# Statistics ahead of products with a, and Q's halves turned by DMA instead of TensorE

### What is the reference?

```python
xn = _layernorm(x)                      # (1250, 1024)
# graph attention
h = xn @ W                              # 1024 x 1024
al = h @ a_l; ar = h @ a_r
e = exp(-leaky_relu(al[src] + ar[dst]))
...
# linear attention, 16 heads of 64
q, k, v = split(xn @ w_qkv.T)
q = softmax(q, axis=-1)                 # over the 64 features of a head
k = softmax(k, axis=-2)                 # over the nodes
context = einsum('bhnd,bhne->bhde', k, v)
attn = einsum('bhnd,bhde->bhne', q, context)
out = attn @ w_proj.T + b_proj
```

### Which lines change?

In the first half of x @ W, VectorE takes the statistics of tile t + 2, then the low halves of tile t + 1, then the scale of tile t + 2, then the products of tile t - 1 with a, which had followed the eviction of their own tile. The statistics of tile 1 come ahead of the first weight conversions, and ScalarE evicts the high halves of tile 0 before it normalises tile 1.

In the Q stage TensorE's transposes go. ScalarE writes the high half of the softmax, VectorE the low half, both untransposed in SBUF (`q_hl`, two buffers each), and ScalarE issues one transposing DMA for each half into `qt`. ScalarE takes the high half before the exponential of the next tile, VectorE the low half between its subtraction and its sum. The mix waits at its start for all tiles but the last two, and at tile 8 for those. ScalarE's loop over the Q tiles is written out in full, and TensorE's over the mix has three tiles outside of the loop.

```diff
+        q_hl = [[at(f"q_hl{u}{p}", 180 + 2 * u + p, [P, HALF], F16) for p in range(2)] for u in range(2)]
...
                 if g == 0:
                     ln_deviation(1, 1)
+                    xt_high(0, 0)
                     ln_norm(1, 1)
-                    xt_high(0, 0)
...
-            def q_turn(qh, t, u):
-                act.wait_ge(q_mm, NT * qh + t + 1)
-                act.activation(qt[0][:, 4 * qh:4 * qh + 4, ds(t * P, P)], ps[:, 6 + u, :].rearrange("p (k n) -> p k n", k=4),
-                               ACT.Copy, scale=Q_UP).then_inc(q_hi, 1)
+            def q_high(qh, t, u, n):
+
+                act.wait_ge(q_norm, NT * qh + t + 1)
+                if n is not None:
+                    act.wait_ge(qt_ld[u], 32 * n)
+                act.activation(q_hl[u][0][:, :], q_s[u][:, :], ACT.Copy, scale=Q_UP).then_inc(q_hi, 1)
+                act.wait_ge(q_hi, NT * qh + t + 1)
+                act.dma_start_transpose(qt[0][:, 4 * qh:4 * qh + 4, ds(t * P, P)], q_hl[u][0][:, :]).then_inc(qt_ld[u], 16)
+
+            def q_low_turn(qh, t, u):
+                act.wait_ge(q_lo, NT * qh + t + 1)
+                act.dma_start_transpose(qt[1][:, 4 * qh:4 * qh + 4, ds(t * P, P)], q_hl[u][1][:, :]).then_inc(qt_ld[u], 16)
...
+                    done = (qh, t - 1, 1 - u) if not (isinstance(t, int) and t == 0) else (0, NT - 1, 1) if qh else None
+                    if done:
+                        q_high(*done, before(*((qh, t, i) if not (isinstance(t, int) and t == 0) else (0, NT, None))))
                     act.wait_ge(g_free, G_BASE[J_Q + qh] + t + 3)
                     act.activation(q_s[u][:, :], q_s[u][:, :], ACT.Exp, scale=1.0 / (X_UP * W_UP)).then_inc(q_exp, 1)
-                    if not (isinstance(t, int) and t == 0):
-                        q_turn(qh, t - 1, 1 - u)
-                    elif qh == 1:
-                        q_turn(0, NT - 1, 1)
+                    if done:
+                        q_low_turn(*done)
...
-            def q_turn(g, u):
-
-                pe.wait_ge(q_norm, g + 1)
-                pe.wait_ge(qt_done, g + 1)
-                for k in range(4):
-                    mm = pe.transpose(ps[:, 6 + u, k * P:(k + 1) * P], q_s[u][:, k * P:(k + 1) * P], ident[:, :])
-                mm.then_inc(q_mm, 1)
...
             pe.wait_ge(m_done, 2 * KD + 2)
+            for u in range(2):
+                pe.wait_ge(qt_ld[u], 32 * (NT - 1))
...
-                if isinstance(t, int) and t == NT - 1:
-                    pe.wait_ge(qt_done, 2 * NT + 2)
+                if isinstance(t, int) and t >= NT - 2:
+                    pe.wait_ge(qt_ld[u], 32 * NT)
...
+            def al_of(half, t, u):
+
+                dve.wait_ge(g_hi, G_BASE[half] + t + 1)
+                dve.wait_ge(g_free, G_BASE[half] + t + 2)
+                for q in range(2):
+                    ins = dve.scalar_tensor_tensor(junk[q][:, :], ps[:, 4 + u, :], 1.0 / (X_UP * W_UP), a_b[:, q, half * HALF:(half + 1) * HALF],
+                                                   ALU.mult, ALU.mult, accum_out=al_part[:, q, half, ds(t, 1)])
+                ins.then_inc(g_free, 1)
...
-                    if half == 0 and not (isinstance(t, int) and t > NT - 3):
-                        ln_stats(t + 2, u, turns(t, u, i, s) + 1)
-                        ln_scale(t + 2, u)
-                    if half == 0 and not (isinstance(t, int) and t == NT - 1):
-                        xt_low(t + 1, 1 - u)
+                    if half == 0:
+                        ahead = not (isinstance(t, int) and t > NT - 3)
+                        if ahead:
+                            ln_stats(t + 2, u, turns(t, u, i, s) + 1)
+                        if not (isinstance(t, int) and t == NT - 1):
+                            xt_low(t + 1, 1 - u)
+                        if ahead:
+                            ln_scale(t + 2, u)
+                        if not (isinstance(t, int) and t == 0):
+                            al_of(0, t - 1, 1 - u)
...
             ln_stats(0, 0, 1)
             ln_scale(0, 0)
+            ln_stats(1, 1, 1)
...
                 if g == 0:
-                    ln_stats(1, 1, 1)
                     ln_scale(1, 1)
                     xt_low(0, 0)
             dve.wait_ge(a_ld, 32)
             tiles(dve, h_low(0), 3)
+            al_of(0, NT - 1, 1)
...
+            def q_low(qh, t, u):
                 dve.wait_ge(q_hi, NT * qh + t + 1)
-                dve.scalar_tensor_tensor(qt[1][o], ps[:, 6 + u, :].rearrange("p (k n) -> p k n", k=4), Q_UP, qt[0][o],
-                                         ALU.mult, ALU.subtract).then_inc(qt_done, 1)
+                dve.scalar_tensor_tensor(q_hl[u][1][:, :], q_s[u][:, :], Q_UP, q_hl[u][0][:, :], ALU.mult, ALU.subtract).then_inc(q_lo, 1)
...
                     dve.tensor_tensor(s3, q3, qred[:, u, 0, :].to_broadcast([P, 8, 64]), ALU.subtract).then_inc(g_free, 1)
+                    if not (isinstance(t, int) and t == 0):
+                        q_low(qh, t - 1, 1 - u)
+                    elif qh == 1:
+                        q_low(0, NT - 1, 1)
                     dve.wait_ge(q_exp, NT * qh + t + 1)
```

More of the change, by code:

```diff
@@ L243, in build @@
         ctx_mm = sem("ctx_mm"); ctx_hi = sem("ctx_hi"); ctx_done = sem("ctx_done")
-        q_exp = sem("q_exp"); q_norm = sem("q_norm"); q_mm = sem("q_mm"); q_hi = sem("q_hi"); qt_done = sem("qt_done")
+        q_exp = sem("q_exp"); q_norm = sem("q_norm"); q_hi = sem("q_hi"); q_lo = sem("q_lo"); qt_ld = [sem(f"qt_ld{u}") for u in range(2)]
         dve_q = sem("dve_q")
@@ L792, in _, with before @@
                 act.wait_ge(x1_st[u], 16 * NT // 2)
-            def q_turn(qh, t, u):
-                act.wait_ge(q_mm, NT * qh + t + 1)
-                act.activation(qt[0][:, 4 * qh:4 * qh + 4, ds(t * P, P)], ps[:, 6 + u, :].rearrange("p (k n) -> p k n", k=4),
-                               ACT.Copy, scale=Q_UP).then_inc(q_hi, 1)
+            def q_high(qh, t, u, n):
[8 more added lines that the diff above has]
+                act.dma_start_transpose(qt[1][:, 4 * qh:4 * qh + 4, ds(t * P, P)], q_hl[u][1][:, :]).then_inc(qt_ld[u], 16)
+            def before(qh, t, i):
+                n = NT // 2 * qh + ((t - 1) // 2 if isinstance(t, int) else i)
+                return None if isinstance(n, int) and n == 0 else n
             for qh in range(2):
@@ L818, in q_body @@
                                            scale=rks[:, ds(c, 1)]).then_inc(m_hi, 1)
-                tiles(act, q_body)
+                tiles(act, q_body, NT - 1)
             def mix_act(t, u, i, s):
@@ L839, in _ @@
             act.wait_ge(lnw_ready, 2)
-            q_turn(1, NT - 1, 1)
+            q_high(1, NT - 1, 1, before(1, NT, None))
+            q_low_turn(1, NT - 1, 1)
             tiles(act, mix_act)
@@ L918, in _ @@
             pe.sem_inc(g_free, 2)
-            for s_ in (gnn_free, x2_ready, qt_done):
+            for s_ in (gnn_free, x2_ready):
                 pe.sem_inc(s_, 2)
@@ L1123, in q_body @@
                     gemm(J_Q + qh, t, u)
[L1124 to L1127, removed]
                     if i is not None and qh == 1:
@@ L1164, in mix_body @@
             def mix_body(t, u, i, s):
-                if isinstance(t, int) and t == NT - 1:
-                    pe.wait_ge(qt_done, 2 * NT + 2)
+                if isinstance(t, int) and t >= NT - 2:
+                    pe.wait_ge(qt_ld[u], 32 * NT)
                 mix(t, u, slice(0, KD - 1))
                 if isinstance(t, int) and t == 0:
-                    q_turn(2 * NT - 1, 1)
                     pe.wait_ge(g_free, G_BASE[J_Q + 1] + NT + 2)
@@ L1175, in mix_body @@
                     route(t - 1)
-            tiles(pe, mix_body)
+            tiles(pe, mix_body, 3)
             route_turn(NT - 1, 1)
@@ L1367, in body @@
                                              ALU.mult, ALU.subtract)
[L1368 to L1374, removed]
+                    if half == 1:
+                        al_of(1, t, u)
+                        if isinstance(t, int) and t == 0:
+                            ranges()
                 return body
@@ L1551, in _ @@
                 dve.wait_ge(x1_st[u], 16 * NT // 2)
-            def q_turn(qh, t, u):
-                o = (slice(None), slice(4 * qh, 4 * qh + 4), ds(t * P, P))
+            def q_low(qh, t, u):
                 dve.wait_ge(q_hi, NT * qh + t + 1)
-                dve.scalar_tensor_tensor(qt[1][o], ps[:, 6 + u, :].rearrange("p (k n) -> p k n", k=4), Q_UP, qt[0][o],
-                                         ALU.mult, ALU.subtract).then_inc(qt_done, 1)
+                dve.scalar_tensor_tensor(q_hl[u][1][:, :], q_s[u][:, :], Q_UP, q_hl[u][0][:, :], ALU.mult, ALU.subtract).then_inc(q_lo, 1)
             for qh in range(2):
@@ L1577, in q_body @@
                     dve.tensor_tensor(s3, s3, qred[:, u, 2, :].to_broadcast([P, 8, 64]), ALU.mult).then_inc(q_norm, 1)
[L1578 to L1581, removed]
                     if i is not None and qh == 1:
```

(2 more changed lines are left out.)

### Where does the old version spend its time?

One profiled execution on the slowest core, in us unless ns is written; L12 is line 12 of the kernel. 1 busy time (PEld: TensorE's weight loads), 2 busy tenths in 40 slices (PEclk: granted clock), 3 DMA queues, 4 the chain that ended last, 5 costly groups with the idle time before them and its releaser, 6 DMA issues.

```text
span 1273.8 us, 19927 instructions
## 1 busy us (share of the span) xinstructions
PE 1200.0 (94%) x6583; PEld 636.3 (50%) x6584; DVE 791.1 (62%) x1351; ACT 376.2 (30%) x553; POOL 203.4 (16%) x180
## 2 busy tenths in 40 slices
PE   5899999999999999998999999858999999999994
PEld 3444565566654544444544555544444454444552
DVE  6875576637752599947786545455855747647542
ACT  5432233212322122312253322214432533324310
POOL 2400010001100233310000000010332213323211
PEclk9999999989998999999999999859999999999998
DMA  6301121212121234321122445319958658575221
GB/s 233 123 25 58 42 72 42 79 35 64 58 65 35 75 110 142 124 76 48 38 70 83 165 165 161 115 61 357 330 181 273 230 173 310 177 256 194 94 95 51
DMA packets 63689, 161.93 MB, mean 127 GB/s; under 512 B 9594, under 2 KB 10410, under 8 KB 63632
## 3 DMA queue, kind: packets, MB, share of 16 engines
q1 hardware_dynamic: 49648, 113.19, 26.5%
q0 software_dynamic: 13984, 48.00, 11.1%
HBM read 128.76 MB, written 34.22 MB: 128 GB/s over the span
## 4 chain that ended last, share of the span: by engine, by line
PE 77%; DVE 8%; DMA 7%; issue 3%; ACT 2%; POOL 1%; DVEq 0%; SPq 0%; POOLq 0%; ACTq 0%
PE ps L290 23%; PE ps L291 22%; PE ps L293 22%; DMA xg<-xf_scratch,slot_sb 4%; PE ps L986 3%; DVE ew L345 1%; PE ps L1205 1%; PE ps L1161 1%; DMA acc<-out,slot_sb 1%; PE ps L1151 1%; PE ps L1039 1%; PE ps L1112 1%; DVE acc L1726 1%; DMA eb<-in_b 1%; DVE y_sb L1723 1%
## 5 line engine op out<-in xcount | busy, mean ns | idle before, releaser
L290 PE MATMUL ps<-w,xt 128*128 128x512 f16 x480 | 183.3, 382 | 0.0
L291 PE MATMUL ps<-w,xt 128*128 128x512 f16 x480 | 182.9, 381 | 0.0
L293 PE MATMUL ps<-w,xt 128*128 128x512 f16 x480 | 182.9, 381 | 0.0
L291 PE MATMUL ps<-ew,xgt 128*128 128x512 f16 x368 | 141.0, 383 | 0.0
L290 PE MATMUL ps<-ew,xgt 128*128 128x512 f16 x368 | 141.0, 383 | 0.0
L293 PE MATMUL ps<-ew,xgt 128*128 128x512 f16 x368 | 110.2, 381 | 0.0
L633 POOL DMA_INDIRECT xg<-xf_scratch,slot_sb x23 | 56.6, 2461 | 321.9 <-issue 293.1
L870 ACT ACTIVATE ga<-ga 128x512 f32<-128x512 f32 x23 | 14.5, 630 | 217.9 <-DVE ga L1737 217.9
L293 PEld LDWEIGHTS ps<-w,xt 128*128 (+1 forms) x480 | 47.2, 98 | 57.5 <-issue 1.6
L290 PE MATMUL ps<-h,adj 128*128 128x512 f16 x200 | 75.3, 377 | 0.3 <-DVE adj L1466 0.2
L1737 DVE SCALAR_TENSOR_TENSOR ga<-ps,eb 128x512 f32<-128x512 f32 x23 | 15.9, 690 | 96.1 <-PE ps L293 93.1
(11 more groups left out here) (274 smaller groups left out, 2286.7 us busy)
## 6 DMA issues: line engine op xcount, KB each, us to landing
est<-in_W1a SPq DMA_DIRECT2D x64, 256.0 KB, 7.0
est<-in_W1b SPq DMA_DIRECT2D x64, 256.0 KB, 7.7
est<-in_W SPq DMA_DIRECT2D x32, 512.0 KB
stage<-in_wqkv SPq DMA_DIRECT2D x48, 256.0 KB, 2.7
cnt<-cnt_scratch POOLq DMA_DIRECT2D x10, 640.0 KB, 5.2
cnt_scratch<-cnt_sb POOLq DMA_DIRECT2D x26, 240.0 KB, 2.7
x_in<-in_x SPq DMA_DIRECT2D x10, 512.0 KB, 4.5
x<-in_x SPq DMA_DIRECT2D x10, 512.0 KB, 3.3
```

What stands on the lines that cost most here:

```text
L290: pe.matmul(o, lhs[0], rhs[n][0], start=first, stop=False, skip_group_check=True)
L291: pe.matmul(o, lhs[0], rhs[n][1], start=False, stop=False, skip_group_check=True)
L293: mm = pe.matmul(o, lhs[1], rhs[n][0], start=False, stop=last, skip_group_check=True)
```

### How long did it take before?

| | |
|---|---|
| time, median of 3 runs | 1277.48 us (1276.37 to 1279.5) |
| profiled execution: its time, its span | 1275.33 us, 1273.8 us |
| TensorE busy (matmul) | 1200.0 us, 94% |
| VectorE busy | 791.1 us, 62% |
| ScalarE busy | 376.2 us, 30% |
| mean granted clock of TensorE | 0.97 of full speed |
| first half of x @ W, 24 to 65 us: TensorE busy | 36.92 of 41 us |
| Q stage, 570 to 636 us: TensorE busy | 62.22 of 66 us, granted clock 0.97 |
| Q stage, 636 to 704 us: TensorE, VectorE busy | 68.00 and 53.03 of 68 us |

### Faster or slower?

The edit saved 1.4% of the run time.

The changed kernel takes 1257.62 us (median of 4 runs, 1252.58 to 1261.12), the kernel before 1276.92 us (4 runs, 1271.99 to 1279.5): ratio 0.9855, interval 0.9819 to 0.9892. That is 19.3 us less, and by the interval 13.8 to 23.1 us.

The account below looks back on a forecast made before the run. TensorE was taken to set the pace in both places, stopping for VectorE's chain in the first half. Gains of 6.5 + 8.8 + 2 = 17.3 us, less about 2 us given back, left 1262 us, range 1256 to 1273.

Parts of the forecast that it names:

- VectorE's new order in the first half, 6.5 of 8.4 us of waits for normalised rows: First half of x @ W: VectorE fills its pauses with other tiles' work, winning back 6.5 of TensorE's 8.4 us waits.
- The transposes leave TensorE, 8.8 us: Q stage: four transposes hold TensorE 0.44 us a tile; over twenty tiles 8.8 us leave the path.
- The first wait of Q shrinks by 2 us: Q's start: the 3.8 us wait for the first normalised tile becomes one for its subtraction, 2 us gained.
- Tight VectorE turns in Q's second half give back 2 us: Q's second half: projections and their halves crowd VectorE, so about 2 us of the gain are lost.
- No new wait of the mix: Mix: it asks for tiles turned much earlier, the last two only after eight tiles of products; no new wait.
- The strongest way to be slower, 4 us of its queue for each transposing DMA: Q stage: 8 us a tile, some 33 us more, ending near 1304 us; chance of slower overall 0.15.

Follow-up runs that it names:

- its second trace: The kernel before, unchanged, run once more for its trace on the chip of other runs: 1272.63 us (10 runs) against 1273.68, ratio 0.9994.

### Why the prediction came out

The main cause of the gain is that TensorE, which is busy for 94% of the span, stands still less or turns less in the two places of the change. The first half of x @ W ends 5.6 us earlier (88.3 to 82.7 us). The Q stage, from the end of the graph attention to the first product of the mix, is 8.7 us shorter (128.8 to 120.1 us). With the first half's new order alone the kernel took 1269.72 us against 1276.81, with Q's DMA transposes alone 1264.43. The forecast was 1262 us and the measured time is 1257.62; the direction and the two places were right, and several terms of the sum were not.

- *VectorE's new order in the first half, 6.5 of 8.4 us of waits for normalised rows.* It was 5.6: 11.4 - 8.6 = 2.8 us of these waits stayed. Six tiles took 42.1 us and now take 38.4, or 6.4 a tile in place of 7.0, near TensorE's own 6.1; four waits of 0.15 to 0.28 us are left there. The forecast held VectorE's own work, about 6.1 us a tile, to be what remains. VectorE is busy for 32.95 of the 38.35 us of six tiles, 5.5 a tile, and most of what stayed is another wait, 2.0 us for the second tile's rows at 12.54 us. The 1.35 us wait for the third tile's rows went. In this trace ten products behind the first rows run at half rate (0.43 us apart), where three did before; but that is not shown to be what the term lost, as with the new order alone four did, TensorE then waited 0.98 us for the third tile, and the half ended at 82.4 us.
- *The transposes leave TensorE, 8.8 us.* The size is right for the work alone: put back into the changed kernel as idle work, with nobody waiting, they lengthened the Q stage by 3.7 us and filled 4.2 us of time that TensorE had free, 7.9 us together for the 19 tiles ahead of the mix. So in the changed kernel their absence wins only 3.7 us: with the idle ones, as many transposes as before, the Q stage was already 5.0 us shorter than in the kernel before (123.8 against 128.8 us), as nobody waited.
- *The first wait of Q shrinks by 2 us.* This term was too small. The wait itself fell from 3.8 to 1.9 us, as said, but behind the long one TensorE had also run at half rate: the granted clock is 0.71 from 575 to 580 us before and 1.00 now, and the slow transposes and seven slow products cost 1.7 us more, so the term is 3.6 us. With only that wait put back into the changed kernel, the Q stage grew from 120.1 to 124.3 us. Products 0.43 us apart behind the idle stretch are the lower level of the clock, 1.2 GHz, and 0.22 us the higher, 2.4 GHz. The Trainium skill, "TensorE: Matmul & The Clock Gate", section "What's actually happening", says that the engine's clock is 1.2 GHz by default and activity brings it to 2.4; the traces agree.
- *Tight VectorE turns in Q's second half give back 2 us.* The size was near, 3.0 us of gaps ahead of the projections, but the cause as the forecast put it is the step that failed. It is ScalarE: issuing a DMA transpose holds its program for 1.21 us, twice a tile, and one of the two stood ahead of the evictions of the projections, so that these came late and VectorE and then TensorE waited. With the low half's issue moved behind those evictions, and VectorE's work unchanged, the Q stage took 117.0 us in place of 120.1 and these gaps went. The Trainium skill, "DMA: Bandwidth & Descriptors", section "Issuing engines are not separate DMA queues", calls the sequencer's time to start a DMA usually small beside the DMA; here it was 1.21 of the 2.8 us from issue to landing, and it was the part that cost time.
- *No new wait of the mix.* Right: no wait of TensorE for a turned tile appears in the trace of the changed kernel.
- *The strongest way to be slower, 4 us of its queue for each transposing DMA.* It did not come: a DMA of this kind landed 2.8 us after its issue (2.4 to 5.6), and no wait of ScalarE for a free buffer shows.

As the traces have them the terms are 5.6 + 8.4 + 3.6 - 3.0 = 14.6 us, where 8.4 is 19 tiles of 0.44 us; the forecast's were 6.5 + 8.8 + 2 - 2 = 15.3. That the sums are this close is partly luck: one term was 1.6 us too small and the others together 2.3 too favourable. The two stages are 5.6 + 8.7 = 14.3 us shorter in the traces. The medians differ by 19.3 us (13.8 to 23.1); 14.3 lies in that interval, near its end. The 5 us between are where the two traced executions lie among the others: the changed kernel's, 1261.12 us, was the longest of its four, and that of the kernel before, 1275.33, lies 1.6 us below its median. The stages that the change doesn't touch scatter by that much from one execution to another, most of all in TensorE's wait for gathered rows in the experts, 8.8 to 15.3 us over the traces. Whether part of the 5 us is the change's stays open.

### What carries over to other kernels?

Where the bounding engine does a chore that a DMA can do, count what the chore makes it wait for beside the chore's own time: here Q's transposes without their wait already left the Q stage 5.0 us shorter, and leaving them out gave 3.7 us more. And ask what issuing the DMA holds up: two issues of 1.21 us a tile on a ScalarE that is busy for 30% of the span put back 3.0 us of the traced Q stage, and these went once the issue in the way stood behind what the other engines waited for. Price a wait of TensorE with the products behind it: cutting a 3.8 us wait to 1.9 was worth 3.6 in the traces, since the clock no longer fell. Last, fill an engine's pauses with work of the tile before; once the loop is at the bounding engine's own pace, here 6.4 us a tile against 6.1, there is little more to have.

### What did the runs show that was not expected?

- The DMA transposes, in the changed kernel's view of the tile they read: instructions with minimum, median and maximum ns, first and last start in us, who waited for them, and the time to landing.

```profile
L802 ACTq DMA_TRANSPOSE qt<-q_hl x20: 1206/1207/1314, 572.1 to 680.7; - x20
...
L806 ACTq DMA_TRANSPOSE qt<-q_hl x20: 1206/1207/1914, 574.0 to 682.0; - x20
...
who waited for it (us, times):
  ACT m L832: 11.4, 8
...
DMA to landing us min/median/max: 2.4/2.8/5.6
```

ScalarE's queue is held 1.21 us by nearly each of them, and the eviction of the projections (m) stood idle 11.4 us in eight tiles behind them.

- At the start of the changed kernel the products are 0.43 us apart from 14.30 to 18.54 us, the pace of 1.2 GHz, while the record of the granted clock has 1.00 for that stretch. The spacing of the matmuls tells the rate there, the record doesn't.
- With the first wait put back alone, TensorE idled 3.4 us and fourteen products ran at the lower pace; in the kernel before, seven did behind 3.8 us, in its second trace four behind 3.2. The price of such a wait varies from one execution to another.
